# Loads taken in turn, a parameter setup moved to the next stage, and small TensorE products put elsewhere, in an eight-core fusion model

**Trace summary.** How to read it: one execution, slowest core, us unless ns; L and a number is a source line. 1 busy time by engine, 2 the same in 40 slices (tenths; PEclk the granted TensorE clock), 3 DMA queues, 4 the chain that set the end, 5 groups by cost and what they waited for, 6 DMA issues and landing times. The chain is left out here.

```text
span 479.3 us, 8456 instructions; the slowest of 8 cores (454.8 to 479.3 us)
## 1 busy us (share of the span) xinstructions
PE 446.8 (93%) x3075; PEld 335.8 (70%) x3075; DVE 288.4 (60%) x689; ACT 245.4 (51%) x501; POOL 163.7 (34%) x122
## 2 busy tenths in 40 slices
PE   1939999999999999999999989999989989999995
PEld 1917788677777777777766655657966867788884
DVE  3884854454444445555558999996668565444443
ACT  3754354433333334444448967666444547566662
POOL 3000693000553364349802722322008410245440
PEclk9957876788888889999999999999999978999999
DMA  7705950007489778780030200000049000567600
GB/s 190 245 4 144 283 119 2 1 0 182 132 273 300 178 271 233 177 182 2 1 119 15 66 1 1 2 1 0 1 106 240 2 7 2 116 132 174 157 1 25
DMA packets 26253, 49.01 MB, mean 102 GB/s; under 512 B 3747, under 2 KB 18956, under 8 KB 25572
## 3 DMA queue, kind: packets, MB, share of 16 engines
q1 hardware_dynamic: 25940, 48.32, 38.6%
q10 hardware_dynamic: 272, 0.16, 0.1%
HBM read 48.13 MB, written 0.29 MB: 101 GB/s over the span
## 5 line engine op out<-in xcount | busy, mean ns | idle before, releaser
L1237 DVE TENSOR_TENSOR ex_lo<-PS,ex_hi 128x372 bf16<-128x372 f32 x108 | 58.9, 546 | 70.9 <-ACT ex_hi L1192 70.4
L860 POOL TENSOR_TENSOR ex_ul<-ex_f 128x1536 bf16<-128x1536 f32 (+1 forms) x18 | 39.2, 2177 | 151.5 <-DMA ex_fd<-ex_down_dram 151.5
L1142 PE MATMUL PS<-ex_fd,ex_hi 128*124 128x192 bf16 x324 | 82.7, 255 | 0.9 <-DVE ex_lo L1237 0.9
L1144 PE MATMUL PS<-ex_fd,ex_lo 128*124 128x192 bf16 x324 | 82.5, 255 | 0.0
L1143 PE MATMUL PS<-ex_dl,ex_hi 128*124 128x192 bf16 x324 | 81.4, 251 | 0.0
L1192 ACT ACTIVATE ex_hi<-PS 128x372 bf16<-128x372 f32 x108 | 51.9, 481 | 38.5 <-DVE PS L1223 37.0
L1223 DVE TENSOR_TENSOR PS<-ex_sg,PS 128x372 f32<-128x372 f32 x60 | 33.0, 550 | 47.2 <-ACT ex_sg L1184 47.2
L1184 ACT ACTIVATE ex_sg<-PS 128x372 f32<-128x372 f32 x60 | 28.9, 481 | 59.4 <-PE PS L1125 59.4
L1121 PE MATMUL PS<-ex_xh,ex_f 128*128 128x372 bf16 x168 | 57.4, 342 | 0.9 <-issue 0.9
L1124 PE MATMUL PS<-ex_xr,ex_f 128*128 128x372 bf16 x168 | 57.8, 344 | 0.0
L1123 PE MATMUL PS<-ex_xh,ex_ul 128*128 128x372 bf16 x168 | 57.7, 343 | 0.0
(11 more groups left out here) (314 smaller groups left out, 853.4 us busy)
## 6 DMA issues: line engine op xcount, KB each, us to landing
ex_f<-ex_up_dram SPq DMA_DIRECT2D x28, 384.0 KB, 8.4
ex_fd<-ex_down_dram SPq DMA_DIRECT2D x18, 576.0 KB, 10.4
ex_f<-ex_up_dram SPq DMA_DIRECT2D x10, 768.0 KB, 6.5
ex_f<-ex_up_dram SPq DMA_DIRECT2D x16, 192.0 KB, 6.2
mm_wr<-mm_wr_dram SPq DMA_DIRECT2D x1, 2304.0 KB, 16.0
mm_wr<-emb_dram SPq DMA_DIRECT2D x6, 352.0 KB, 10.3
mm_wi<-mm_wi_dram SPq DMA_DIRECT2D x2, 1024.0 KB, 14.0
mm_wo<-mm_wo_dram SPq DMA_DIRECT2D x1, 1728.0 KB, 14.5
```

Source lines behind the costliest of these rows:

```text
L860: po.tensor_tensor(self.ul[:, h, :], self.f0[:, h, :], self.high(self.f0, h, every), ALU.subtract)
L1142: pe.matmul(y, hi[:, c % NB, t], dh, start=(c == 0 and j != 1), stop=False)
L1144: ins = pe.matmul(y, lo[:, c % NB, t], dh, start=False, stop=(c == IC - 1 and j != 0))
L1237: v.tensor_tensor(lo[:, c % NB, :], up_bank(n), hi[:, c % NB, :], ALU.subtract).then_inc(lo_ready, 1)
```

**Timings so far.**

| what | value |
|---|---|
| time, median of 3 runs | 481.56 us (481.39 to 481.76) |
| the profiled execution's own time | 481.09 us |
| its span on the slowest core (core 3) | 479.3 us |
| spans of cores 2, 3, 4, 5 | 476.8, 479.3, 478.0, 478.5 us |
| their mean granted TensorE clock | 0.912, 0.910, 0.912, 0.912 |
| spans of cores 0, 1, 6, 7 | 458.6, 456.8, 457.7, 454.8 us |
| their mean granted TensorE clock | 0.964, 0.973, 0.977, 0.977 |
| busy on core 3: PE, DVE, ACT, POOL | 446.8, 288.4, 245.4, 163.7 us |

**Computes.**

```python
def tok(x, W, b):                       # patches: [32, 16, 768]
    return jnp.einsum('bnd,ed->bne', patches(x), W) + b

def attn0(x, ...):                      # the channel maxima run over all 32 samples
    global_max_x = jnp.abs(x).max(axis=(0, 1))
    channel_scale = round_ln_pow2(global_max_x ** 0.35 / abs(qkv_weight).max(0) ** 0.65)
    h = einsum(x / channel_scale, qkv_weight * channel_scale) + qkv_bias
    q, k, v = heads(h)                  # 12 heads of 16
    return softmax(q k^T * scale) v @ proj_weight.T + proj_bias

def ffn0(x, ...):                       # 8 routed experts, top 2, and 2 shared ones
    scores = softmax(x @ gate_w.T)
    out = shared.mean + sum_e combine[:, e] * (silu(x gw_e) * (x uw_e)) dw_e
...
    theta = 0.001 + 2.999 * sigmoid(theta_raw)   # the mixer's parameters
    w_int = exp(w_int_raw) / (exp(w_int_raw) + 1e-6)
    slopes = softplus(decay_slopes); log_tw = -slopes * dist
```

**Modification.** The embedding's loads are issued in another order: text group 0, patch chunks 0 and 1, text group 1, chunks 2 and 3, group 2, chunks 4 and 5, the bias, group 3, and then the identity matrix, which only the transposes read. The 20 small products ahead of the patch products go. The mixer's parameter setup (ScalarE and VectorE work on some small tiles, and the load of its activation table) leaves the embedding; it runs in the first attention, its ScalarE half in two parts. Both attentions issue three small products after each of the last three units and three more before the first of the last two turns; both routers issue two between the logits of one tile and the next.

```diff
-                text(0)
-                text(1)
+                def pixels(c):
+                    sp.dma_start(emb[:, c, :], a["emb"][:, c, :]).then_inc(chunk_in[c], 16)
+
+                for g in TEXT[:-1]:
+                    text(g)
+                    pixels(2 * g)
+                    pixels(2 * g + 1)
+                sp.dma_start(bp[:, :], a["tok_b"]).then_inc(fixed_in, 16)
+                text(TEXT[-1])
                 sp.dma_start(k.ident[:, :], a["c_ident"]).then_inc(unit_in, 16)
-                text(2)
-                text(3)
-                sp.dma_start(bp[:, :], a["tok_b"]).then_inc(fixed_in, 16)
-                for c in range(KC):
-                    sp.dma_start(emb[:, c, :], a["emb"][:, c, :]).then_inc(chunk_in[c], 16)
...
                 spread_of(0)
-                setup_vector(v)
                 scale_of(0)
...
                 pe.wait_ge(consts, 3)
-                pe.wait_ge(unit_in, 16)
-                k.keep_busy(pe, 20)
...
+                pe.wait_ge(unit_in, 16)
...
                 mw.load_small(act)
-                setup_scalar(act)
...
@@ attention
                 ready(v)
+                if setup:
+                    setup_vector(v)
...
+                if setup:
+                    setup_first(act)
                 ready(act)
...
                 keep_q()
                 keep_k()
+                if setup:
+                    setup_second(act)
                 keep_last_q()
...
                     if n >= 6 and n % NC == 0:
                         turn_o(n // NC - 2)
+                    if n >= NU - 3:
+                        k.keep_busy(pe, 3, SB[0])
...
                 weigh(NU - 1)
                 pe.wait_ge(s["s_free"], NU)
+                k.keep_busy(pe, 3, TB[0])
                 turn_o(SPG - 2)
...
@@ Router.logits
             ins = pe.matmul(y, k.x1[0:D1, c], eb.g1[:, :], start=False, stop=True)
+            if t < NTILE - 1:
+                k.keep_busy(pe, 2, 5)
...
@@ mixer_setup
-    def scalar(act):
-        act.preload_act_table_set("natural_log_exp_and_others")
+    def first(act):
...
+    def second(act):
         act.wait_ge(s["tw_ready"], 1)
         act.activation(tw[:, :], tw[:, :], ACT.Exp, scale=hp[:, 7:8]).then_inc(s["tw_a"], 1)
-        act.wait_ge(s["par_ready"], 2)
...
     def vector(v):
+        v.wait_ge(mw.small_in, 16 * len(mw.small_loads))
```

More of the change, by code:

```diff
@@ L133, in embed @@
         x_turned = k.sem(ctx, "em_x_turned")
-        setup_scalar, setup_vector = mixer_setup(k, ctx, mw)
         TEXT = (0, 1, 2, 3)
@@ L470, in load, with attention @@
             sp.dma_start(dst, src).then_inc(self.w_in, 16)
-def attention(k, tag, resid, aw, spread, smooth=False, sync_work=None, pool_work=None, twice=None, twice_column=None):
+def attention(k, tag, resid, aw, spread, smooth=False, sync_work=None, pool_work=None, twice=None, twice_column=None, setup=None):
     nc = k.nc
@@ L499, in attention @@
         outer = inner = None
+        if setup:
+            setup_first, setup_second, setup_vector = mixer_setup(k, ctx, setup)
         if twice:
@@ L1372, in vector @@
         v.tensor_scalar(par[:, TMP, :], par[:, PSA, :], -1.0, None, ALU.mult)
-    return scalar, vector
+    return first, second, vector
 def memory_mixer(k, tag, mw, spread, sync_work):
@@ L1984, in program @@
             embed(k, a, first_loads, mw, aw)
-            attention(k, "at1_", k.H, aw, spread, smooth=True, sync_work=expert_loads, pool_work=first_low)
+            attention(k, "at1_", k.H, aw, spread, smooth=True, sync_work=expert_loads, pool_work=first_low, setup=mw)
             experts(k, "ex1_", cw, NE + 2, eb, True, True, k.H, spread, sync_more=mw.load_part, pool_more=mw.scale)
```

**After the run.** Change in run time: -3.2%.

The change made the kernel faster by 3.2%: 465.87 us (464.5 to 469.14, 4 runs) against 481.66 us (481.39 to 482.12, 4 runs), a ratio of 0.9676 (95% interval 0.9589 to 0.9764). The forecast was 478.0 us, within 470 to 482.

The account below looks back on a forecast made before the run. VectorE and ScalarE were taken to bound the embedding, TensorE the attention's end and expert layers. Embedding -2.4, setup +0.3 and two layers -1.4 sum to -3.5 us, so 478.0 us, 8 in 10 between 470 and 482.

Parts of the forecast that it names:

- the stretch stays: Granted clock: the long stretch at 0.81 was assumed to stay, and was called the widest uncertainty.
- the other case: Long stretch at 0.81: if less work in the first 20 us spared it, time falls towards 455 to 459 us.
- cost nothing: Embedding: the 20 leading products that go were in time before the first chunk and cost nothing.
- The embedding was forecast at 2.4 us: Embedding: setup gone lets root 0 start 2.8 us earlier; the last text group's later landing leaves a 2.4 us gain.
- start near 19 us: Embedding: last text group lands at roughly 18.6 us, so it could start near 19 instead of 21.73 us.
- charged 0.3 us: First attention: the moved setup fits into waits of ScalarE and VectorE; 0.3 us charged.
- 0.7 us for each layer: Attention ends and routers: higher clock returns about 2 us each place, less small products' cost; 0.7 us net per layer.
- took TensorE to set that pace: Attention's end and expert layers: TensorE sets the pace, with granted clock 0.59 from 70 to 74 us.

**Why the prediction was wrong.**

**The main cause of the result is a stretch at a granted clock of 0.81 that the change mostly keeps away.** The prediction gave the change 3.5 us, 478.0 in all, and assumed that the stretch stays; the kernel took 465.87 us against 481.66. It did name the other case: if less work in the first 20 us spared it, the time would fall towards 455 to 459 us, but it left that outside its range. In the kernel before, 0.81, which is neither of the clock's two levels of 1.2 and 2.4 GHz but between them, held on four cores, apart from pauses in which the clock fell to 0.50, from 18 us (cores 2 and 3) or 21 to 22 us (4 and 5) to 181 or 182 us and cost them some 20 us each: 476.8 to 479.3 us against 454.8 to 458.6 us on the cores without it. As the slowest core sets the time, one pair of cores is enough.

**What brings it on is the 20 leading small products with the patch products in one piece behind them.** Before, TensorE of core 3 ran the leading products from 9.7 us on, which took 0.2 us apiece, and then all 48 records of patch products back to back at 8 in each us from the first. Without the leading products these begin at 5 in each us. The experiments that bear on it:
- with only the 20 leading products taken out, the time fell from 481.14 to 464.09 us in one session, with none of six runs disturbed (two cores or more at a mean clock under 0.935) against eleven of eleven; in another session one of eight was, at 527 us with a whole die at 0.80 to 0.85, against eleven of 23 of the kernel before, one of them at 527 us too;
- with the leading products kept, but 36 more small products put between the patch products of the kernel before, one of seven runs was disturbed and the time was 465.12 us;
- with the whole change, but the patch products held back until they ran in one piece behind the leading products, all seven runs were disturbed, at 484.75 us, in the session of the two kernels above (the change itself was not run on that chip);
- with only the loads put in turn, which makes TensorE wait between the chunks, one of ten runs was disturbed, and with the whole change and the leading products back none of ten, where the kernel before had eleven of 23;
- with the whole change, two of six on a chip where the kernel before had ten of eleven, and two of seven with TensorE filled up by small products between the chunks;
- with only the small products added to attentions and routers, three of four were disturbed.

The first and the second of these each end the stretch nearly always, and the third has it in every run with the loads in their new order, so neither an unbroken TensorE nor the order of the transfers is enough by itself. The change does both things that end it: the leading products are gone, and with the loads in turn TensorE waits between the chunks, so that no more than 32 of the 48 records run in one piece in the profiled execution. The step of the prediction that failed is that the long stretch stays, and with it that the leading products "cost nothing", since they are done before the first chunk: they were in time, and yet taking them out alone is worth as much as the whole change.

That the leading products matter because they bring the patch products to the full clock from the first is the reading that fits these counts, but it isn't shown. Without them the later patch products ran at 8 in each us and in one piece as well, for 5 us on core 0, and the clock stayed whole. Nor does the piece decide it core by core: in the profiled execution of the kernel before, core 0 ran it in 8.07 us and kept its clock, and with the products held back three cores ran it in 7.97 us and kept theirs. Which pair of cores is taken in an execution stays open.

The level agrees with the Trainium skill ("TensorE: Matmul & The Clock Gate", section "Seeing it yourself"): it tells of a limiter on peak current that takes a die to 13/16 of 2.4 GHz, which is 0.81. Two of its statements differ from these traces. It says that the whole die is taken, and here it was pairs of cores, as 2 and 3 of one die and 4 and 5 of the other. It says that the limit holds while the load lasts, and here the clock came back at 181 us in the middle of the experts, and with the changed kernel the experts of the profiled execution ran at 1.00 on all eight cores, whose TensorE was busy for all of 120 to 140 us.

**The embedding was forecast at 2.4 us and gave next to nothing.** The setup did leave the path: the first root came at 8.80 us on core 3, where a table load had held it to 11.81. But the prediction looked at the landing of the last text group alone and let it start near 19 us. Group 1 now lands behind two patch chunks, and VectorE waited 2.67 us for it; from there the chain of groups ran at its own pace, and the last group started at 21.40 us instead of 21.73. In the mean over the cores it started at 21.4 us, before at 21.2, and the first attention's products at 41.05 us, before at 41.26. With the loads in turn alone, the ratio to undisturbed runs of the kernel before was 1.0027 (0.9964 to 1.009).

**The setup in the first attention cost nothing that shows.** It was charged 0.3 us. From that attention's first products to the ten small products at its end the change took 31.0 us on every core; with the small products added alone, and the setup still in the embedding, it was 31.1 us on the cores whose clock held.

**The clock at the attentions' ends did rise, but the gain was not there.** The prediction counted 0.7 us for each layer. In the first attention the clock of core 3 from 70 to 74 us went from 0.59 to 1.00, and the 31.0 us from its first products to the ten at its end were 31.8 to 33.3 us in the kernel that had only lost its leading products. TensorE reached those ten products at 72.1 and 72.2 us with the change (means over the cores in two profiled executions), against 73.8 and 74.2 us in two executions of that other kernel, each of the four in another session. The expert layer then started at 76.3 and 76.8 us against 76.4 and 76.8. On seven of eight cores of each execution of the change it started 0.35 us after GpSimd had split the first expert weights, for whose transfer GpSimd had waited (1.82 us on core 3). The prediction took TensorE to set that pace; it was GpSimd and the transfers behind it. In the second attention, which has no such wait, the small products are worth something. Its mean clock on core 2 was 0.91 without them and 1.00 with them; the two timelines from its first small products to the next block, first without (the leading products alone gone) and then with them (the whole change), are:

```profile
330.73 1.25 PE L62 MATMUL PS<-ident 128*128 128x256 bf16 x10 [1.37 <-PEq L1450]
...
368.80 1.03 PE L62 MATMUL PS<-ident 128*128 128x256 bf16 x8 [0.30 <-PEq L539]
```

```profile
327.47 1.25 PE L62 MATMUL PS<-ident 128*128 128x256 bf16 x10 [1.37 <-PEq L1462]
...
363.44 1.03 PE L62 MATMUL PS<-ident 128*128 128x256 bf16 x8 [0.39 <-PEq L540]
```

The attention took 38.07 us without and 35.97 us with them. On cores whose clock held anyway (0, 1 and 4) it took 35.1 us without them, so the products cost 0.8 us where they aren't needed.

**All in all**, on undisturbed runs the parts of the change are worth about half a per cent each: the time is 0.994 (0.9916 to 0.9965) of the kernel before with the leading products gone alone, 0.9956 (0.9919 to 0.9993) with everything but that. Of the 3.2%, between 2.3 and 2.8 points are the stretch: the kernel before took 468.3 us without it and 479.4 with it (medians) in one session, and 467.5 (one run) and 481.0 in another.

What stays open is why the patch products do it and the experts' products, on which TensorE is as busy, do not; products of other data were not tried, nor was the timing of the cores against each other. Whether the whole die at 0.80 to 0.85 (527 us) has the same origin was not looked into.

**What to carry to other kernels.**

Where a group of cores shows a mean clock some per cent below the others, look first in fine windows for the instant at which it falls and what TensorE did there: a burst in the first 20 us cost this kernel 20 us over the 160 us that followed, and products that stand ahead of it, to keep TensorE busy, helped to bring it about. Time a change of this kind in many runs and several sessions and list the clocks of all cores, since the same kernel was disturbed in 11 of 23 runs on one chip and in 11 of 11 on another. And before a stage's end is quickened, see which engine ends it: here the first attention's gain went into a wait for GpSimd.

**What the runs showed of the hardware that was not expected.**

- The stretch at 0.81, apart from the pauses in which the clock fell to 0.50, has nearly the same length whenever it begins: about 18 to 181 us on core 3 of the kernel before, about 23.5 to 185 us on core 0 with the patch products held back, about 18.6 to 178 us on core 0 with only the small products added.
- By the mean clocks it takes cores in pairs (0 and 1, 2 and 3, 4 and 5, 6 and 7), from one pair to all four, and which ones changes from run to run of one kernel. Cores of other pairs that ran the same products in one piece kept their clock.
- In the three traced executions that have it, it doesn't come back: after it the same dense expert work ran at 1.00, as from 200 to 240 us on core 3 of the kernel before, where TensorE was busy throughout.
